# A linear attention with one solve per token: gate and square sums moved to VectorE between the rows of the solve, both output parts in one bank, residual and forget offset added by TensorE

## The diff under test

- GpSimd no longer computes the sums of squares, the product with the gate, the sum of the two output parts, the forget offset, the sign of the log forget and the residual. It gets one new product, the solution times its decay (`decayed_solution`), ahead of the key products, and of the state only two operations are left (ScalarE scales the old state).
- VectorE does the gate product straight from PSUM and the two sums of squares by one reduction each. These stand at fixed rows of the elimination: for the first chunk of a pair the gate at row 7, the sums of the output and of the next keys at row 8; for the second at rows 13, 14 and 15.
- The part from the state is added in PSUM to the part from the segment, after the fourth segment product; the decayed solution gets its own transposes and its own copy out.
- TensorE adds the residual (identity times x) and the forget offset (a two-row product).
- The solves of VectorE, a loop of 8 turns with 2 in each, become 2, a loop of 2 turns with 6 in each, and 2.
- The loads are split over two queues, so that the first projection waits for 8 of them; VectorE, not GpSimd, makes the key sums of the first chunks, and the weight products come after the first projection.

```diff
@@ sync: loads
+            for dst, src in first:                     # 8 loads, 9 others from ScalarE's queue
+                sp.dma_start(dst, io[src]).then_inc(s["here"], 16)
...
@@ tensor: forget projection, output, state, residual
+                pe.matmul(bk[5][:, D + H:D + 3 * H], dleft[:], drow[:, bass.ds(a, 1), :].rearrange("p o h -> p (o h)"), start=True, stop=False)
...
+            def turn_decayed(n):
+                pe.wait_ge(s["qf_done"], ONE + n + 1)
+                pe.wait_ge(s["og_done"], ONE + n)
+                pe.wait_ge(s["qft_done"], ONE + n)
+                for k in range(C):
+                    mm = pe.transpose(bk[7][:, D + k * P:D + (k + 1) * P], qf[:, k * P:(k + 1) * P], ident[:])
+                mm.then_inc(s["qf_turned"], 1)
...
             def from_state(n):
-                pe.wait_ge(s["qst_done"], ONE + n + 1)
-                pe.wait_ge(s["o7_moved"], ONE + n)
                 pe.wait_ge(s["st_done"], ONE + n)
                 for k in range(C):
-                    mm = pe.matmul(bk[7][:, k * P:(k + 1) * P], qsT[:, k, :], state[:, k, :], start=True, stop=True)
+                    mm = pe.matmul(bk[7][:, k * P:(k + 1) * P], qfT[:, k, :], state[:, k, :], start=False, stop=k == C - 1)
...
             def through_wo(n):
...
                 for m in range(C):
+                    pe.matmul(bk[6][:, D + m * L:D + (m + 1) * L], ident[:], xr[:, m, :], start=True, stop=False)
...
             def slot(n, g, p, a, c):
                 if n is not None:
                     turn_solution(n, c)
+                    state_decay(n, p)
                 if p is not None:
                     sums(p, c)
                 if n is not None:
-                    from_state(n)
                     scores(n, p, 0)
...
                     scores(n, p, 1)
+                    turn_decayed(n)
                     from_segment(n, c, 0)
...
                     from_segment(n, c, 3)
+                    from_state(n)
                     next_state(n, c)
@@ scalar: slot
                     matrices(p, c, 0)
                 if n is not None:
-                    outputs(n)
                     state_parts(n, a)
                 if a is not None:
                     forget_parts(a)
+                    log_parts(a)
                 if p is not None:
                     matrices(p, c, 1)
+                    take_vg(p, n, c)
                 if n is not None:
                     square(n)
-                if p is not None:
-                    take_vg(p, n, c)
                 if a is not None:
                     take_qk(a)
-                    log_parts(a)
                 if p is not None:
                     gate_log(p, c)
+                    matrices(p, c, 2)
                 if n is not None:
                     norm_log(n)
-                if p is not None:
-                    matrices(p, c, 2)
-                if n is not None:
                     norm_exp(n)
...
                     spread_log_forget(a, c + 1)
+                    key_norms(a)
@@ gpsimd
+            def decayed_solution(n):
+                pool.wait_ge(s["qs_done"], ONE + n + 1)
+                pool.wait_ge(s["qf_turned"], ONE + n)
+                op(by_head(qf[:]), by_head(qs[:]), bc(eF[:, bass.ds(n, 1), :].rearrange("p o h -> p (o h)"), DH), ALU.mult, "qf_done")
...
-            def outputs(n, c):
-                u, q = ring(c)
-                pool.wait_ge(s["o7_moved"], ONE + n + 1)
-                pool.wait_ge(s["osq_done"], ONE + n)
-                op(oi, oi, bc(eF[:, bass.ds(n, 1), :].rearrange("p o h -> p (o h)"), DH), ALU.mult, "oi_done", n + 1)
-                op(o, o, oi, ALU.add, "o_done", n + 1)
-                pool.wait_ge(s["gate_done"], ONE + n + 1)
-                op(og[:], o, by_head(gate[:, u, q, :]), ALU.mult, "og_done", n + 1)
...
             def slot(n, g, p, a, c):
+                if n is not None:
+                    decayed_solution(n)
                 if p is not None:
                     keys(p, n, c)
                     carry(p)
                 if n is not None:
-                    for d in range(4):
-                        weights(n, c, d)
-                    outputs(n, c)
+                    weights(n, c, 0)
+                    weights(n, c, 1)
+                    weights(n, c, 2)
+                    weights(n, c, 3)
+                    new_state(n)
                 if a is not None:
-                    forget(a)
-                if n is not None:
-                    new_state(n)
-                    square_sums(n)
-                if a is not None:
-                    key_sums(a)
                     log_forget(a, c + 1)
-                if n is not None:
-                    normed(n)
                 if p is not None:
                     decayed_keys(p, n, c)
                 if n is not None:
-                    add(n)
+                    normed(n)
@@ vector
+            def key_sums(a):
+                dve.wait_ge(s["sqk_done"], ONE + a + 1)
+                dve.wait_ge(s["rln_done"], ONE + a)
+                dve.tensor_reduce(ssum[:], sqk[:], AX.X, ALU.add).then_inc(s["ksum"], 1)
+
+            def gated(n, u, q):
+                dve.wait_ge(s["inter_mm"], ONE + n + 1)
+                dve.wait_ge(s["on_done"], ONE + n)
+                dve.wait_ge(s["osq_done"], ONE + n)
+                dve.wait_ge(s["gate_done"], ONE + n + 1)
+                dve.tensor_tensor(og[:].rearrange("p h d -> p (h d)"), bk[7][:, 0:D], gate[:, u, q, :], ALU.mult).then_inc(s["og_done"], 1)
+
+            def out_sums(n):
+                dve.wait_ge(s["osq_done"], ONE + n + 1)
+                dve.wait_ge(s["oln_done"], ONE + n)
+                dve.tensor_reduce(osum[:], osq[:], AX.X, ALU.add).then_inc(s["osum_done"], 1)
...
                 for k in range(DH):
                     m = DH - k
-                    far = []
+                    for q, (at_gate, at_sums, at_next) in enumerate(AT):
+                        if k == at_gate and n is not None:
+                            gated(n + q, 1 - u, q)
+                        if k == at_sums and n is not None:
+                            out_sums(n + q)
+                        if k == at_next and p is not None and not (last_a and q == 1):
+                            key_sums(p + q + 1)
...
-            with dve.Fori(0, NGRP // 2) as i:
-                for u in range(2):
-                    assert solve(2 * i + u, u, (2 * i + u) * STEPS) == STEPS
+            AT = ((7, 8, 8), (13, 14, 15))
...
+            assert solve(0, 0, 0, None, 2, False) == STEPS
+            solve(1, 1, STEPS, 0, 4, False)
+            with dve.Fori(0, 2) as i:
+                for r in range(6):
+                    g = 6 * i + 2 + r
+                    solve(g, r % 2, g * STEPS, g * SEG - SEG, g * SEG + SEG, False)
+            solve(14, 0, 14 * STEPS, 26, 30, True)
+            solve(15, 1, 15 * STEPS, 28, None, False)
```

More of the change, by code:

```diff
@@ L1642, in mesa_attention @@
     sqk = st.sb("qk_square", [P, 2 * H, DH])
[L1643 to L1644 removed]
+    qk, ssum = st.sb("qk", [P, 2 * D]), st.sb("key_sums", [P, 2 * H])
     rln, rn = st.sb("qk_norm_ln", [P, 2 * H]), st.sb("qk_inverse", [P, 2 * H])
[L1646 removed]
+    zabs, zexp, zln, zmin = (st.sb(n, [P, H]) for n in ("zf_abs", "zf_exp", "zf_ln", "zf_relu"))
     eb, eb1, beta = (st.sb(n, [P, H]) for n in ("eb", "eb1", "beta"))
@@ L1692, in mesa_attention @@
-    names = ("here consts lam1 lam2 lam_done wo_ready gw_mm gw_ready carrier "
-             "x_here xr_here v_mm qk_mm fb_mm sqk_done eb_done v_moved gexp_done gln_done gate_done zf_done zabs_done zexp_done zln_done zmin_done "
-             "zneg_done lf_done eb1_done beta_done sum8 sum4 sum2 sum1 rln_done rn_done y_done kn_done kb_done kk_done f_mm f0_done total_done ef_done eg_done "
+    first = [(wfb[:], "mesa_wfb"), (drow[:], "mesa_delta_rows"), (dleft[:], "mesa_delta_left"), (wqk[:], "mesa_wqk"), (ident[:], "identity"),
+             (upto[:], "mesa_upto"), (after[:], "mesa_after"), (negf[:], "mesa_neg")]
@@ L1730, in _ @@
             sp.dma_start(xs[:, 0], io["x"][:, :, 0:L]).then_inc(s["x_here"], 16)
+            for dst, src in first:
+                sp.dma_start(dst, io[src]).then_inc(s["here"], 16)
+            sp.wait_ge(s["fb_mm"], ONE + 1)
             sp.dma_start(xs[:, 1], io["x"][:, :, L:2 * L]).then_inc(s["x_here"], 16)
-            for dst, src in loads:
-                sp.dma_start(dst, io[src]).then_inc(s["here"], 16)
             def slot(n, g, p, a, c):
@@ L1760, in _ @@
         def _(pe):
[L1761 to L1766, removed]
+            pe.wait_ge(s["here"], ONE + 16 * len(first))
             def project_qk(a, c):
@@ L1795, in sums, with state_decay @@
                 pe.matmul(bk[3][0:H, 2 * H + 1:2 * H + 2], lf[:, u, q, :], upto[:, L - 1:L], start=True, stop=True).then_inc(s["f_mm"], 1)
+            def state_decay(n, p):
+                pe.wait_ge(s["total_done"], ONE + n + 1)
```

(95 more changed lines are left out.)

146 lines of the change are left out of this document (58 added, 88 removed).

## The program it belongs to

```python
def _L0_attn_ref(x, Wq, Wk, Wv, Wf, Wbet, Wo, delta, lamb_params, norm_weight, gate_w1, gate_w2):
    # b=4, n=1024, 16 heads of 16
    q, k, v = x @ Wq, x @ Wk, x @ Wv
    log_f = jax.nn.log_sigmoid(x @ Wf + delta)
    beta = jax.nn.sigmoid(x @ Wbet)
    lamb = (jax.nn.softplus(lamb_params) + LAMBDA_LOWER).reshape(h, dh)
    q = l2norm(q)                       # x * rsqrt(sum(x*x) + 1e-6), per head
    k = l2norm(k)
    def step(carry, inp):
        h_kk, h_kv = carry
        qt, kt, vt, ft, bt = inp
        fexp = jnp.exp(ft)[..., None, None]
        bkt = bt[..., None] * kt
        h_kk = fexp * h_kk + jnp.einsum('bhi,bhj->bhij', bkt, kt)
        h_kv = fexp * h_kv + jnp.einsum('bhi,bhj->bhij', bkt, vt)
        A = h_kk + diag_lamb
        qs = cg_solve(A, qt, CG_ITERS)  # a 16x16 system per token and head
        ot = jnp.einsum('bhi,bhij->bhj', qs, h_kv)
        return ((h_kk, h_kv), ot)
    ...
    gate = jax.nn.sigmoid(x @ gate_w1 @ gate_w2).reshape(b, n, h, dh)
    og = o * gate
    og = og * jax.lax.rsqrt(jnp.mean(og * og, axis=-1, keepdims=True) + NORM_EPS)
    return (og.reshape(b, n, d) * norm_weight) @ Wo

x = _layernorm(x + _L0_attn_ref(x, ...), axis=-1)
...   # five more stages, untouched
```

## Baseline

| | |
|---|---|
| median of 3 runs | 5355.07 us (5351.85 to 5358.62) |
| the profiled execution | 5352.39 us, span 5350.6 us |
| VectorE busy in the span | 2996.8 us (56%) |
| GpSimd busy in the span | 1414.1 us (26%) |
| ScalarE busy in the span | 2012.4 us (38%) |
| TensorE busy in the span | 4092.3 us (76%) |

### Profiler output for the unedited kernel

How to read it: one execution, slowest core, us unless ns; L and a number is a source line. 1 busy time by engine, 2 the same in 40 slices (tenths; PEclk the granted TensorE clock), 3 DMA queues, 4 the chain that set the end, 5 groups by cost and what they waited for, 6 DMA issues and landing times. The chain is left out here.

```text
span 5350.6 us, 57721 instructions
## 1 busy us (share of the span) xinstructions
PE 4092.3 (76%) x16350; PEld 2405.0 (45%) x16350; DVE 2996.8 (56%) x5841; ACT 2012.4 (38%) x4173; POOL 1414.1 (26%) x1713
## 2 busy tenths in 40 slices
PE   5465565566555445667989899889998999999999
PEld 3343353444434432334757576633333444444443
DVE  4999999999999944664756566623343000000001
ACT  5344444444444223553535344545553111111112
POOL 5566666666666520001100000101111000000000
PEclk8566666666667557777989898989998999999999
DMA  0000000000000010001000000000002000000000
GB/s 18 6 8 9 7 8 7 9 7 8 9 7 7 7 37 29 0 0 32 1 1 0 1 1 1 0 20 0 0 0 87 0 0 0 0 0 0 0 0 32
DMA packets 41880, 47.86 MB, mean 9 GB/s; under 512 B 6075, under 2 KB 34283, under 8 KB 40632
## 3 DMA queue, kind: packets, MB, share of 16 engines
q1 hardware_dynamic: 40632, 45.16, 2.5%
q0 software_dynamic: 1024, 0.28, 0.1%
HBM read 36.49 MB, written 8.39 MB: 8 GB/s over the span
## 5 line engine op out<-in xcount | busy, mean ns | idle before, releaser
L411 DVE SCALAR_TENSOR_TENSOR all_x<-ffn_bank,ffn_row_scales,all_x 128x512 f32 (+1 forms) x16 | 12.0, 751 | 972.7 <-PE ffn_bank L367 972.7
L2379 DVE TENSOR_TENSOR mesa_far_products<-mesa_far_products 128x128 f32<-128x128 f32 (+22 forms) x656 | 485.4, 740 | 3.3
L358 PE MATMUL ffn_bank<-ffn_hidden_b,ffn_h 128*128 128x512 f32 x1024 | 440.8, 592 | 0.0
L346 PE MATMUL ffn_bank<-ffn_hidden_a,ffn_h 128*128 128x512 f32 x1024 | 440.8, 592 | 0.0
L2371 DVE TENSOR_TENSOR mesa_far_products<-mesa_U 128x1760 f32<-128x1760 f32 (+3 forms) x224 | 423.0, 1888 | 0.0
L2198 POOL TENSOR_TENSOR mesa_kk<-mesa_k_beta,mesa_k 128x240 f32<-128x240 f32 (+15 forms) x512 | 373.8, 767 | 4.7 <-POOL mesa_k_beta L2198 4.1
L1866 PE MATMUL mesa_bank<-mesa_v,mesa_weights 128*128 128x16 f32 x1024 | 196.2, 335 | 227.2 <-POOL mesa_weights L2198 227.2
L124 POOL TENSOR_TENSOR ln1c_x_sum<-all_x 128x512 f32<-128x512 f32 x7 | 8.9, 1273 | 1243.6 <-POOLq L53 1234.9
L1866 PEld LDWEIGHTS mesa_bank<-mesa_v,mesa_weights 128*128 128x128 f32 x1024 | 198.5, 289 | 253.6 <-POOL mesa_weights L2198 241.7
L346 PEld LDWEIGHTS ffn_bank<-ffn_hidden_a,ffn_h 128*128 128x128 f32 x1024 | 194.6, 190 | 244.9 <-issue 243.0
L358 PEld LDWEIGHTS ffn_bank<-ffn_hidden_b,ffn_h 128*128 128x128 f32 x1024 | 194.6, 190 | 244.9 <-issue 244.9
(11 more groups left out here) (458 smaller groups left out, 9362.6 us busy)
## 6 DMA issues: line engine op xcount, KB each, us to landing
mesa_x_chunk<-in_x SPq DMA_DIRECT2D x32, 128.0 KB, 2.5
mesa_x_residual<-in_x SPq DMA_DIRECT2D x32, 128.0 KB, 2.5
x_out<-mesa_wo_out SPq DMA_DIRECT2D x32, 128.0 KB, 2.2
all_x<-x_out SPq DMA_DIRECT2D x8, 512.0 KB, 7.7
ffn_h<-in_h1T SPq DMA_DIRECT2D x1, 4096.0 KB, 15.9
ffn_h<-in_h2T SPq DMA_DIRECT2D x1, 4096.0 KB, 24.8
x_out<-all_x SPq DMA_DIRECT2D x8, 512.0 KB, 3.1
nsa_mask_float<-in_nsa_mask SPq DMA_DIRECT2D x8, 136.0 KB, 2.1
```

Source lines behind the costliest of these rows:

```text
L346: mm = pe.matmul(ps[4 + m % 2][:], h1[:, c, m * P:(m + 1) * P], ha[:, c, :], start=c == 0, stop=c == CI - 1)
L358: mm = pe.matmul(ps[4 + m % 2][:], h2[:, c, m * P:(m + 1) * P], hb[:, c, :], start=c == 0, stop=c == CI - 1)
L2379: a = step(dve.tensor_tensor(far_p[:, 0:half * size, :], far_p[:, 0:half * size, :], far_p[:, (left - half) * size:left * size, :], ALU.add))
```

## Forecast, written ahead of the run

It took VectorE's solve, coupled to two slots by the fixed rows, to pace the first attention at about 116 us a cycle. Cycles (0 to 20 us), first projection (8) and last slots (8) save about 30: 5322 us, range 5245 to 5380.

## Timing with the edit

Change in run time: +0.5%.

The changed kernel takes 5382.57 us (median of 6 runs, 5375.58 to 5393.51), the kernel before in the same session 5356.84 us (5348.56 to 5363.96). The ratio is 1.005, 95% interval 1.0034 to 1.0066: half a per cent slower. Forecast were 5322 us, with 5245 to 5380 us as the range.

What follows compares the result with a forecast made beforehand.

Steps and rivals of the forecast that it cites:

- The way to slower that it named: Second output of a pair comes near 95 us, the cycle takes 119 to 120, time 5375 us; slower had chance 0.22.
- The mechanism: In the first attention, gates at fixed rows 7 and 13 couple the slots to VectorE's solve; cycle about 116 us.
- its three terms: Steady cycle: first slot ends near 58 us, second output 33 to 34 later, row 13 to the end about 24.
- The stall itself: At row 13 VectorE, there at 84 us, waits some 7 us for the second output, there at 91.
- The relief of VectorE: Less GpSimd work speeds the solve by 8 us, VectorE's six new operations cost 3; alone, a cycle near 109 us.
- 0.44 us of VectorE for each us of GpSimd: Solve's slowdown beside GpSimd work, from 98 us beside 37.84 and 115 beside 76.85; 20 us removed gives 8 a cycle.
- An earlier first projection: At the kernel's start, the first projection comes earlier and saves some 8 us.
- The lean last slots: At the end of the first attention, the last slots with less work save some 8 us.
- the forecast's own terms, 0 to 20, 8 and 8 us: Gains over the whole kernel: 13 cycles 0 to 20 us, first projection some 8, last slots some 8; about 30 in all.

## Afterwards

### Why the prediction was wrong

The forecast was 5322 us, faster; measured were 5382.57 us, slower by 0.5%, and above the range of 5245 to 5380 us. The way to slower that it named came true in the main: cycles of 119 to 120 us, 5375 us in all. Point by point; a cycle is the time from the start of one solve to the next, and two slots, in each of which the other engines make the output of one chunk, run beside each solve.

**What makes the changed kernel slow: the gate of the second chunk stands at row 13 of the elimination, and VectorE waits there for an output that isn't ready.** The wait is 64.6 us in 12 cycles, 5.4 us each, and 0.8 us more for ScalarE's square of the gated output. With the second gate at row 15 and its sums in the back substitution the waits are gone, the cycle falls from 119.2 to 113.5 us and the kernel takes 5302.5 us. With the first gate one row earlier (row 6) the first slot ends 5.2 us earlier and the second output comes earlier with it, the wait falls to 9.3 us in all, and the kernel takes 5319.8 us. Both are faster than the kernel before (5358.6 us beside them), and both do exactly the same work as the changed kernel.

**The mechanism was seen, two of its three terms were too small.** The prediction added the cycle up from a first slot of 58 us, 33 to 34 us from there to the second output and 24 us from row 13 to the end, about 116 us. Measured, in the mean of the 12 cycles, are 59.8, 33.5 and 25.9 us, together 119.2 us:
- the first slot is 1.8 us longer, because its norm comes 49.7 us after the solve's start and not near 48. The output was ready at 33.3 us in the mean, but gated at 42.1, at row 7, and the sums that the norm needs stand one row behind it;
- from there to the second output the term was right in the mean, though not in any cycle: 35.5 us in five of them, 31.8 to 32.7 us in seven;
- from the second gate to the next solve 24.8 us are usual in the short cycles and 26.7 to 27.0 us in the long ones, where VectorE waits 1.9 us for the square.

The stall itself was forecast at 7 us and measured at 5.4, but that is luck: VectorE was to reach row 13 at 84 us and reached it at 87.9, hardly earlier than in the kernel before (about 89), and the output was to be there at 91 and came at 93.2. The two errors cancel in part.

Work of VectorE between the first gate and row 13 costs nothing in such a chain as long as it is shorter than the wait, and work behind row 13 costs all: 2.4 us of added reductions ahead of row 11 left the kernel at 5346.7 us, no slower, and the same ones at row 15 made the mean cycle 2.8 us longer than the short cycles of the changed kernel.

**The relief of VectorE was overrated.** Without the stall the cycle was to be near 109 us; with the second gate at row 15, where next to nothing waits, it is 113.5 us. The prediction took 0.44 us of VectorE for each us of GpSimd, from the last solve against a steady one, and expected 8 us a cycle. GpSimd lost 23.6 us a cycle, a little more than the 20 us expected, and the solve's own operations about 5 us: 0.2 us per us. In the accounts of a cycle: VectorE's busy time -2.2 (3.0 us of new operations, the solve's own some 5.2 less), shorter waits at the start of the solves -1.7, wait at row 13 +5.4, wait for the square +0.8, together +2.3 us, which is 119.2 less 116.9. Two things were wrong with the 0.44. It compared the lengths of the two stretches, 115 and 98 us, which hold the waits at the solves' starts as well, and these it then counted once more as a saving of their own; VectorE's busy times, 109.90 and 96.55 us, give 0.34. And the last solve of the kernel before had lacked the key products beside it, which the change did not touch. That the small operations removed cost the solve less than the key products do fits the 0.2, but no run shows it.

**The start was forecast with the wrong sign.** An earlier first projection was to give 8 us; the first solve began 7.2 us later. ScalarE computed the norms of the next keys behind 16 copies of 4.8 us in all, and in the first slots the keys wait for nothing else. With the norms back ahead of these copies the first solve began at 78.14 us instead of 87.62, and even that is only 2.3 us ahead of the kernel before. The lean last slots, 8 us, came as forecast (-8.1 us). And the forecast's own terms, 0 to 20, 8 and 8 us, give 16 to 36 us; it took 33, near the upper end.

**What no term had: TensorE's clock at the second output.** In five of the twelve steady cycles TensorE worked at 1.2 GHz up to the second output (granted clock 0.50), which came 35.5 us after the slot's start instead of 32.0, and with what follows the cycle was 5.8 us longer, some 29 us in the twelve. With the norms back in their place only one of twelve was of this kind, and the kernel took 5341.2 us. The trace shows that the clock makes these 3.5 us: from the first weighted product to the output TensorE works without a gap through the same products, which begin 21.4 us after the slot's start in both kinds, and takes 14.1 us where the clock stays at 0.50 and 10.6 us where the last 4 us run at 1.00. No run shows it by setting the clock. The attempt to keep the clock up, with extra products in TensorE's idle time, held it at 1.00 for some 10 us, but TensorE stood idle for 6.0 us after them and worked at 0.50 again from the first weighted product on, so the long cycles stayed (5385.8 us). The page "TensorE: Matmul & The Clock Gate" of the Trainium skill, section "HAM oscillation — how this bites in real kernels", describes a kernel whose TensorE waits between its pieces and starts each one at the lower clock; the trace agrees with its 0.50 behind the 6.0 us idle. Why some cycles are hit and others not is not settled.

### What to carry to other kernels

Work that one engine does for another at a fixed place of its own program ties the two together: ask when the data will be there and when that place is reached, for each such place, and write the cycle as a chain through them. Both errors cost: a place too late (row 7, 9 us behind the ready output in the mean) lengthens the other chain, and a place too early (row 13) stalls the owner; moving the first gate and its sums by one row was worth 63 us here. A coefficient for contention is only good for the instructions that it was read from, so take it from a stretch that differs in just the operations to be removed, and from busy times, not from lengths that hold waits.

### What the runs showed of the hardware

- GpSimd's 16 key products took 13.60 us beside the solve's operations and 10.28 us when VectorE ran seven reductions, 2.36 us, in the same stretch. Added work on VectorE made GpSimd faster. The kernel was 36 us faster with it, but less than 1 us a cycle of that is seen in the second output's own time; the rest is that TensorE stayed at its lower clock in no second slot, and why is open. The page "SBUF — State Buffer" of the Trainium skill, section "Who interferes with whom", states that an instruction of VectorE with two inputs in SBUF contends with a GpSimd instruction that reads SBUF, and that a reduction never does on trn2; this trace agrees, with the 3.3 us.
- The same set of eight products of 128x16 took 1.73 us at a granted clock of 0.50 and 0.96 us at 1.00, and the 4 products with the state 1.20 against 0.69 us (a long and a short second slot of the changed kernel).
- An edit that should cost nothing or 3 us a cycle can shift the whole by 30 us, through how many cycles meet TensorE at its lower level up to the second output: five of twelve in the changed kernel, one with the norms moved, none with the added reductions.
